# Channels-first inputs in place of transposes, and gate products interleaved with the last projection

**Profiler page.** One profiled execution on the slowest core, in us unless ns is written; L12 is line 12 of the kernel. 1 busy time (PEld: TensorE's weight loads), 2 busy tenths in 40 slices (PEclk: granted clock), 3 DMA queues, 4 the chain that ended last, 5 costly groups with the idle time before them and its releaser, 6 DMA issues.

```text
span 1236.8 us, 29004 instructions
## 1 busy us (share of the span) xinstructions
PE 1174.6 (95%) x9216; PEld 962.2 (78%) x9216; DVE 860.6 (70%) x2801; ACT 671.4 (54%) x2041; POOL 574.1 (46%) x921
## 2 busy tenths in 40 slices
PE   0799999999999999999999999999999999999886
PEld 0688888888888888888888888888888888887654
DVE  2445567676877767687777768677776867776876
ACT  2265555555555555555555555555555655566333
POOL 2353564555364365536436553643555364363330
PEclk9899999999999999999999999999999999999988
DMA  8222223222322222332222233222222322221220
GB/s 277 55 57 61 52 54 88 51 64 70 78 64 67 65 55 63 77 78 67 64 65 57 64 75 78 68 64 64 58 66 72 78 66 60 62 58 47 56 64 29
DMA packets 79160, 85.45 MB, mean 69 GB/s; under 512 B 12706, under 2 KB 66082, under 8 KB 78754
## 3 DMA queue, kind: packets, MB, share of 16 engines
q1 hardware_dynamic: 79012, 83.59, 26.8%
HBM read 20.35 MB, written 4.19 MB: 20 GB/s over the span
## 4 chain that ended last, share of the span: by engine, by line
PE 92%; DVE 2%; POOL 1%; ACT 1%; issue 1%; DMA 0%; SPq 0%; POOLq 0%; DVEq 0%; ACTq 0%
PE bank L582 15%; PE bank L555 10%; PE y_bank L634 9%; PE bank L592 8%; PE bank L611 7%; PE bank L563 7%; PE bank L622 5%; PE bank L726 5%; PE bank L603 4%; PE bank L547 4%; PE bank L699 3%; PE bank L601 3%; PE bank L714 3%; PE bank L658 2%; PE bank L624 2%; PE bank L675 2%
## 5 line engine op out<-in xcount | busy, mean ns | idle before, releaser
L517 POOL TENSOR_SCALAR probs<-probs,row_inv 128x128 f32<-128x128 f32 (+1 forms) x512 | 212.1, 435 | 428.0 <-DVE row_inv L928 426.5
L778 ACT ACTIVATE probs<-scores,neg_max 128x128 f32<-128x128 f32 (+1 forms) x512 | 226.7, 451 | 101.3 <-DVE neg_max L920 90.3
L936 DVE TENSOR_REDUCE m_max<-bank 128x2 f32<-128x512 f32 x256 | 162.3, 682 | 53.1 <-PE bank L699 53.1
L510 POOL TENSOR_TENSOR qk_rot<-qk_rot,rope_sin 128x512 f32<-128x512 f32 x128 | 163.3, 1282 | 51.9 <-DVE rope_sin L911 51.7
L920 DVE CUSTOM_DVE_ANT_0 scores<-bank,mask_s 128x128 f32<-128x128 f32 (+1 forms) x512 | 151.4, 351 | 37.5 <-PE bank L603 37.4
L836 ACT ACTIVATE m_probs<-bank 128x512 f32<-128x512 f32 x256 | 136.1, 598 | 64.5 <-PE bank L714 64.3
L910 DVE TENSOR_TENSOR qk_rot<-bank,rope_s 128x512 f32<-128x512 f32 x128 | 88.3, 690 | 100.5 <-PE bank L582 99.9
L789 ACT ACTIVATE probs_t<-bank 128x384 f32<-128x384 f32 x256 | 110.6, 489 | 47.8 <-PE bank L611 47.8
L533 POOL TENSOR_TENSOR q_inv<-q_ss,power 128x4 f32<-128x4 f32 x128 | 128.4, 1033 | 10.1 <-DVE q_ss L1026 10.1
L634 PE MATMUL y_bank<-wout_s,o_t 128*128 128x256 f32 x512 | 129.6, 386 | 0.0
L582 PE MATMUL bank<-x_t_high,wqkv_high 128*128 128x256 f32 x512 | 114.5, 305 | 1.5 <-DVE x_t_low L884 1.5
(11 more groups left out here) (152 smaller groups left out, 2346.7 us busy)
## 6 DMA issues: line engine op xcount, KB each, us to landing
qk_t<-qk_rot SPq DMA_DIRECT2D x256, 128.0 KB, 2.5
fk_parts<-fk_high SPq DMA_DIRECT2D x128, 64.0 KB, 2.1
fq_parts<-fq_high SPq DMA_DIRECT2D x128, 64.0 KB, 2.1
x_in<-in_x SPq DMA_DIRECT2D x16, 256.0 KB, 3.0
z<-in_x SPq DMA_DIRECT2D x16, 256.0 KB, 2.9
c_in<-in_ctx_in SPq DMA_DIRECT2D x16, 256.0 KB, 3.0
fk_parts<-fk_low SPq DMA_DIRECT2D x64, 64.0 KB, 2.1
fq_parts<-fq_low SPq DMA_DIRECT2D x64, 64.0 KB, 2.1
```

The source lines that it names most:

```text
L510: nc.gpsimd.tensor_tensor(tile, tile, rope_sin[n % 2][:, :], ALU.add).then_inc(rot_done, 1)
L517: ins = nc.gpsimd.tensor_scalar(tile, tile, row_inv[:, n % STAT_SLOTS, t:t + 1], 1.0, ALU.mult, ALU.mult)
L778: ins = nc.scalar.activation(probs[:, n % P_SLOTS, lo:hi], scores[:, n % S_SLOTS, lo:hi], ACT.Exp, bias=neg_max[:, at, t:t + 1], scale=-1. ...
L936: nc.vector.tensor_reduce(m_max[:, quad % 2, at:at + 2], both(ring.bank("m_scores", b, m)), AX.X, ALU.max, negate=True).then_inc(m_max_don ...
```

**Timings so far.**

| | before |
|---|---|
| time, median of 3 | 1236.07 us |
| profiled execution: its own time / span of the trace | 1238.56 us / 1236.8 us |
| TensorE busy | 1174.6 us (95%), 9216 products |
| VectorE busy | 860.6 us (70%) |
| ScalarE busy | 671.4 us (54%) |
| GpSimd busy | 574.1 us (46%) |
| TensorE's idle time ahead of its first product | 34.0 us |
| mean busy share of the DMA engines | 26.8% (the main queue's packets) |

**Computes.**

```python
# x, ctx: (16, 256, 256)
x = layernorm(x + local_attention(x))        # 16 heads of 64, window 128, one block back, rotary
x = layernorm(x + cross_attention(x, ctx))   # one head of 256
# mixture of heads, 16 heads of 16
h = attention(normalised_q(x), k(x), v(x))   # (16, 256, 256), heads side by side
gates = softmax(h @ Wr.T + br)               # 15 routed heads
routed = gates * top3_mask(gates) * 3
sw = softmax(h @ Ws.T + bs)                  # 2 weights
total = (2 * sw[..., 0:1] * sw).sum(-1) + (2 * sw[..., 1:2] * routed).sum(-1)
x = layernorm(x + (h * total) @ Wp.T + bp)
```

**Patch.** The host gives x a second time, and the context only, as (batch, channel, token). The kernel loads these into x_in and c_t with channels on the partitions. The steps xT and cT no longer exist on TensorE and take no bank; ScalarE and VectorE split x from x_in, and c_t is filled by the transfer, after step xv of the batch row before. The step gate of TensorE is gone as a place of its own: inside ffn, each product of 17 columns is followed by the one of 256 columns with the same stationary operand. ScalarE gets a new copy of the projection from its bank into out_s, which sum3 reads. Every number in PLACES and LATER is new; of PLACES the steps that the text speaks of are shown, and declarations are left out.

```diff
@@ -59,86 +59,87 @@
-    "xT": (2197.67,),
-    "unit": (2206.08, 2211.53, 2214.76, 2225.78, 2231.54, 2245.21, 2245.76, 2255.25, 2266.84, 2267.93, 2274.96,
...
-    "cT": (2302.46,),
...
-    "hT": (2586.46,),
-    "gate": (2594.6,),
-    "factor": (2609.22,),
-    "sum3": (2614.64,),
-    "ffn": (2617.76,),
-    "norm3": (2662.25,),
...
+    "cT": (-176.42,),
+    "xT": (-56.33,),
+    "unit": (-48.82, -47.3, -32.37, -19.24, -18.68, -17.45, -7.47, -2.57, 3.56, 4.45, 6.22, 20.24),
...
+    "hT": (340.42,),
...
+    "gate": (350.18,),
+    "factor": (359.49,),
+    "ffn": (370.61,),
+    "sum3": (371.39,),
+    "norm3": (503.71,),
@@ -159,8 +160,10 @@
         return [(name, b, 2 * i), (name, b, 2 * i + 1)]
     if name == "m_scores" or name == "m_again":
         return [(name, b, 2 * i), (name, b, 2 * i + 1)]
-    if name in ("xT", "cT", "x1T", "x2T", "fqT", "hT", "unit", "values", "xk", "xv", "xq", "fq", "fk", "fv",
-                "cross_scores", "cross_turn", "cross_values", "m_turn", "m_values", "m_back", "gate", "ffn"):
+    if name == "ffn":
+        return [("gate", b, 0), step]
+    if name in ("x1T", "x2T", "fqT", "hT", "unit", "values", "xk", "xv", "xq", "fq", "fk", "fv",
+                "cross_scores", "cross_turn", "cross_values", "m_turn", "m_values", "m_back"):
         return [step]
     return []
@@ -319,9 +321,9 @@
                 if unit in PLAIN:
                     return v1_done, b * len(PLAIN) + PLAIN.index(unit) + 1
                 return halves_done, b * len(TURNS) + TURNS.index(unit) + 1
-            per_batch = {"xT": (x_low_done, 1), "scores": (mask_done, H1),
+            per_batch = {"scores": (mask_done, H1),
                          "turn": (turned_done, H1), "values": (o_t_done, PAIRS),
-                         "cT": (c_t_done, 1), "xk": (xk_done, 1), "xv": (xv_done, 1), "x1T": (x1_t_done, 1),
+                         "xk": (xk_done, 1), "xv": (xv_done, 1), "x1T": (x1_t_done, 1),
                          "xq": (xq_done, 1), "cross_scores": (cross_exp_done, 1), "cross_turn": (cross_turned, 1),
                          "cross_values": (z_done[1], 1), "x2T": (x2_t_done, 1), "fq": (fq_sum_done, 1),
                          "fk": (fk_low_done, 1), "fv": (fv_done, 1), "fqT": (fq_low_done, 1),
@@ -342,6 +344,9 @@
         def by_head(tile):
             return tile[:, :, :].rearrange("p t (h d) -> p t h d", d=D3)
+
+        def columns(source, b):
+            return source[b].rearrange("(k p) n -> p k n", p=P)
         qk_flat = qk_t[:, :, :, :, :].rearrange("p s i j n -> p (s i j n)")
@@ -354,7 +359,7 @@
             def _(sp):
                 for staged, k, at, n in pieces:
                     sp.dma_start(staged, w_qkv[k * P:(k + 1) * P, at:at + n]).then_inc(w_qkv_loaded, 16)
-                sp.dma_start(x_in[:, :, :], x[0].rearrange("(t p) c -> p t c", p=P)).then_inc(x_loaded, 16)
+                sp.dma_start(x_in[:, :, :], columns(x_cols, 0)).then_inc(x_loaded, 16)
                 for dst, src in ((ident[:, :], identity), (rope_s[:, :, :, :], rope), (mask_s[:, :], mask)):
                     sp.dma_start(dst, src).then_inc(tables_loaded, 16)
                 sp.dma_start(temp_s[:, :], temperature.partition_broadcast(P)).then_inc(w_loaded, 16)
@@ -368,7 +373,7 @@
                 for tile, v in zip(column.values(), (xbq, xbk, fbk)):
                     sp.dma_start(tile[:, :], v).then_inc(w_loaded, 16)
                 sp.dma_start(x1, x[0].rearrange("(t p) c -> p t c", p=P)).then_inc(x_again_loaded, 16)
-                sp.dma_start(c_in[:, :, :], ctx_in[0].rearrange("(t p) c -> p t c", p=P)).then_inc(c_loaded, 16)
+                sp.dma_start(c_t[:, :, :], columns(ctx_cols, 0)).then_inc(c_loaded, 16)
                 sp.wait_ge(setup_ones, 1)
                 sp.dma_start(fk_parts[P // 2 - 1:P:P // 2, :, :].bitcast(F32).rearrange("p s n -> p (s n)"), ones)\
                     .then_inc(ones_stacked, 16)
@@ -443,11 +448,11 @@
                 for name, b, i in order["sync"]:
                     if name == "xT" and b + 1 < B:
-                        sp.wait_ge(*ring.is_ready("xT", b, 0))
-                        sp.dma_start(x_in[:, :, :], rows(x, b + 1)).then_inc(x_loaded, 16)
+                        sp.wait_ge(x_low_done, b + 1)
+                        sp.dma_start(x_in[:, :, :], columns(x_cols, b + 1)).then_inc(x_loaded, 16)
                     elif name == "cT" and b + 1 < B:
-                        sp.wait_ge(*ring.is_ready("cT", b, 0))
-                        sp.dma_start(c_in[:, :, :], rows(ctx_in, b + 1)).then_inc(c_loaded, 16)
+                        sp.wait_ge(*ring.is_ready("xv", b, 0))
+                        sp.dma_start(c_t[:, :, :], columns(ctx_cols, b + 1)).then_inc(c_loaded, 16)
                     elif name == "z2" and b + 1 < B:
                         sp.wait_ge(*ring.is_ready("x1T", b, 0))
                         sp.wait_ge(z_done[1], b + 1)
@@ -566,10 +571,7 @@
                 for step in order["tensor"]:
                     name, b, i = step
-                    if name == "xT":
-                        pe.wait_ge(x_loaded, (b + 1) * 16)
-                        transposed(step, x_in)
-                    elif name == "unit":
+                    if name == "unit":
                         pe.wait_ge(x_high_done, b + 1)
                         pe.wait_ge(x_low_done, b + 1)
                         bank = ring.take(pe, *step)
@@ -638,11 +640,8 @@
                     elif name == "x1T":
                         pe.wait_ge(layer_done[0], b + 1)
                         transposed(step, x1)
-                    elif name == "cT":
+                    elif name == "xk":
                         pe.wait_ge(c_loaded, (b + 1) * 16)
-                        transposed(step, c_in)
-                    elif name == "xk":
-                        pe.wait_ge(c_t_done, b + 1)
                         by_column(step, c_t, square["xwk"])
                     elif name == "xv":
                         by_row(step, c_t, square["xwv"], C)
@@ -737,11 +736,19 @@
                     elif name == "hT":
                         pe.wait_ge(h_rows_done, (b + 1) * QUADS)
                         transposed(step, h_rows)
-                    elif name == "gate":
+                    elif name == "ffn":
+
                         pe.wait_ge(h_t_done, b + 1)
-                        by_row(step, h_t, gate_ws, NG)
-                    elif name == "ffn":
-                        by_row(step, h_t, square["fwp"], C)
+                        logits, bank = ring.take(pe, "gate", b, 0), ring.take(pe, *step)
+                        for t in range(T):
+                            for k in range(KC):
+                                rows, first, last = h_t[:, k, t * P:(t + 1) * P], k == 0, k == KC - 1
+                                gate = nc.tensor.matmul(logits[:, t * C:t * C + NG], rows, gate_ws[:, k, :],
+                                                        start=first, stop=last)
+                                ins = nc.tensor.matmul(bank[:, t * C:(t + 1) * C], rows, square["fwp"][:, k, :],
+                                                       start=first, stop=last)
+                        gate.then_inc(ring.filled("gate", b, 0), 1)
+                        ins.then_inc(ring.filled(*step), 1)
             @block.scalar
             def _(act):
@@ -761,7 +768,8 @@
                     if name == "xT":
                         if b:
                             act.wait_ge(*ring.is_ready("unit", b - 1, len(UNITS) - 1))
-                        copy(flat(x_t_high), step, x_high_done)
+                        act.wait_ge(x_loaded, (b + 1) * 16)
+                        nc.scalar.activation(flat(x_t_high), flat(x_in), ACT.Copy).then_inc(x_high_done, 1)
                     elif name == "unit" and UNITS[i] in PLAIN:
                         _, t, c = UNITS[i]
                         if b:
@@ -793,10 +801,6 @@
                         if b * PAIRS + i >= O_SLOTS:
                             act.wait_ge(y_ready, b * PAIRS + i + 1 - O_SLOTS)
                         nc.scalar.activation(o_t[:, i % O_SLOTS, :], ring.bank(*step)[:, 0:N], ACT.Copy).then_inc(o_t_done, 1)
-                    elif name == "cT":
-                        if b:
-                            act.wait_ge(*ring.is_ready("xv", b - 1, 0))
-                        copy(flat(c_t), step, c_t_done)
                     elif name == "xk":
                         if b:
                             act.wait_ge(*ring.is_ready("cross_scores", b - 1, 0))
@@ -845,6 +849,12 @@
                         if b:
                             act.wait_ge(*ring.is_ready("ffn", b - 1, 0))
                         copy(flat(h_t), step, h_t_done)
+                    elif name == "ffn":
+                        act.wait_ge(*ring.is_ready(*step))
+                        if b:
+                            act.wait_ge(out_stored, b * 16)
```

(109 more changed lines are left out.)

**Outcome.** Run time stayed within half a per cent, down by 0.42%.

The kernel after takes 1230.91 us (median of 6 runs, 1228.44 to 1231.99) against 1235.8 us before on the same chip: ratio 0.9958, 95% interval 0.9947 to 0.9969. It is 4.9 us faster, not the 15 us of the forecast.

What follows compares the result with a forecast made beforehand. The prediction took TensorE to bound the kernel: 1236.1 us, less 14.1 for transposes, less 1 at the start, plus 2 for the bare gate at the end, less 2 for reordered fill and drain, gives 1221 us; range 1212 to 1230.

Steps and rivals of the forecast that it cites:

- 14.1 us of transposes: On TensorE, eight input transposes a batch go: 2 x 0.44 x 16 = 14.1 us less, all on the path.
- 1 us at the start: At the kernel's start, the first batch's four transposes run at a lower clock: perhaps 1 us more gained.
- the bare gate: At the end, the last batch's softmax and top-3 on VectorE lose their cover: up to 3.4 us, 2 taken.
- the new order: In fill and drain, reordering may shift 2 to 5 us either way; 2 us taken in favour.
- TensorE bounds the kernel: Between 200 and 600 us TensorE is always busy, so steady time falls only by what its own work shrinks.
- Alternating gate and projection: In TensorE's ffn, alternation is priced at nothing: 680 ns per pair in either order.
- ScalarE's copy is even: ScalarE swaps the copy of c_t for one of the projection, at no net cost.
- the inputs' terms: Gains from the removed input transposes: 14.1 us on TensorE's path and perhaps 1 us more at the start.
- The strongest way to the other side: TensorE waits over 1 us a batch, at single buffers or a bank ScalarE frees: 1240 us; slower has chance 0.06.

**Why the prediction was wrong.**

The time was forecast at 1221 us (1212 to 1230), from 1236.1 us less 14.1 us of transposes, less 1 us at the start, plus 2 us at the end for the bare gate, less 2 us for the new order. It came out at 1230.91 us, 4.9 us faster (ratio 0.9958, interval 0.9947 to 0.9969). The direction was right; the gain was a third of the forecast.

**The main cause: the new order of TensorE's list, forecast to give 2 us, costs part of what the transposes gave.** With the same code and the old order, a steady batch row takes 71.17 us; with the new order it takes 71.41 us, TensorE busy all the time in both and at the granted clock of 1.00. With the channels-first inputs alone in the old order a steady batch row took 71.16 us; against that, the new order costs 11 x 0.25 = 2.7 us over eleven batch rows (785.5 us for 782.8), and some 1.9 us more went in fill and drain. The kernel with these inputs alone took 1224.7 us (ratio 0.9902, interval 0.9879 to 0.9924), a gain of 12 us.

**The mechanism in the steady part: changes of the array's layout.** TensorE's products use its array in four layouts: all of it (full), two row tiles of 64 rows, two column tiles of 64 columns, or four column tiles of 32. Moving three steps of TensorE in the kernel before by less than 1 us each in its table of places, so that the layout changes 31 times per batch row instead of 25, made it 1250.6 us (ratio 1.0111, interval 1.009 to 1.0132) without a single added product: 1.17 us per batch row, 0.19 us per change. The new order has 27 changes. Where the extra time lies can be read from the traces: the distance from each pass to the next start, summed by layout over nine steady batch rows, in us per batch row, with the number of unbroken stretches of that layout:

| kernel | changes | full | two row tiles | two column tiles | four column tiles | pitch |
|---|---|---|---|---|---|---|
| before | 25 | 51.38 (8) | 10.82 (9) | 5.80 (4) | 4.00 (4) | 72.01 |
| inputs alone, old order | 25 | 50.55 (8) | 10.80 (9) | 5.80 (4) | 4.00 (4) | 71.16 |
| all new code, old order | 25 | 50.57 (8) | 10.79 (9) | 5.80 (4) | 4.00 (4) | 71.17 |
| after | 27 | 50.44 (8) | 11.01 (10) | 5.95 (5) | 4.00 (4) | 71.41 |
| before with six more changes | 31 | 51.98 (11) | 11.39 (12) | 5.80 (4) | 4.00 (4) | 73.17 |

The products of each layout are the same in all five, but for the eight transposes, which are full. The transposes give their 0.8 us. Against the same code in the old order, the kernel after has one stretch of row tiles more, which costs 0.22 us, and one of two column tiles more, 0.15 us; its eight full stretches, which begin with other steps, are 0.14 us shorter, in sum 0.24 us. The six added changes are three full and three row-tiled stretches more, 0.59 and 0.57 us. The column-tiled values show it in the chain. Before, 16 passes stand together and take 1.45 us:

```profile
502.92 0.58 PE bank L622 x4
503.50 0.22 PE bank L624 x4
503.72 0.43 PE bank L622 x4
504.15 0.22 PE bank L624 x4
504.37 1.00 PE bank L726 x16
```

After, one of the four such stretches is split into two of eight passes, which take 0.80 us each: 1.60 us for 1.45 us. Here is one of them, and behind it four row-tiled passes alone, which take 0.43 us where four inside a row-tiled stretch (L698) take 0.23 us:

```profile
506.99 0.23 PE bank L698 x4
...
507.88 0.58 PE bank L624 x4
508.46 0.22 PE bank L626 x4
508.68 1.00 PE bank L725 x16
509.68 0.43 PE bank L713 x4
```

The Trainium skill, "TensorEngine Tiling (Array Packing)", Key Properties, says that changing the tiling mode drains the TensorE; the traces agree in that each change costs time, 0.15 to 0.22 us per added stretch. Two attempts to take changes out of the new order ended in new waits (1281.8 and 1274.1 us), so the time of a kernel with the new order and fewer changes was not measured.

Point by point:

- *TensorE bounds the kernel, so time falls by what its own work shrinks.* The bound was right, before and after. The step that failed is that work was taken as a sum of passes, each with a fixed price. A pass costs what its neighbours make it cost: the eight passes of the cross-attention scores took 1.92 us behind row-tiled products and 1.73 us behind full ones. The new order was seen in the diff, and judged for waits and for fill and drain, not for what stands beside what.
- *The transposes are worth 0.44 us each four, 14.1 us in all, and not the 20.6 us of their busy time.* Right. The inputs alone took 13.3 us off the span (1236.8 to 1223.5) and 0.85 us off each batch row, against 0.87 us forecast. With the 1 us at the start the forecast for them was 15.1 us, 1.8 us more.
- *The start gives 1 us more.* Nearly: the first product that writes v began at 40.7 us instead of 41.6.
- *Alternating gate and projection is worth nothing.* Right: with the gate's passes in a block at the same place the pitch was the same 71.41 us, and the 16 passes took 2.62 us either way. The price under it was off: the gate's eight passes were taken at 0.99 us, and 0.19 us of that was the change of layout ahead of them; behind full products they took 0.80 us.
- *The last gate's chain is bare at the end, 2 us.* Right, in size too: 2.1 us lay between the last product and the last sum, and from the first of the 16 passes of gate and projection to that sum it took 7.55 us instead of 5.26 us, 2.3 us more. Put back in a block, they took 6.22 us.
- *The new order gives 2 us in fill and drain.* Wrong, and the largest miss. Eleven pitches subtracted, fill and drain took 444.7 us before and 444.7 us after, where the inputs alone in the old order left 440.7 us. Of the 4.0 us, 2.1 us are the bare gate (7.55 us against 5.45 us with the inputs alone). Of the other 1.9 us, some 1.2 us (5 x 0.24, an estimate) would be the order's price in the other five batch rows. The clock may have a part: ahead of its last step TensorE was busy for 17.7 us at the granted clock of 0.50 in this trace, and for 14.1 us with the inputs alone. No run separates the two, so the cause of the 1.9 us stays open.
- *ScalarE's copy is even.* Right in the steady part (71.16 and 71.17 us without and with the new code, in the old order). At the end it runs beside the gate's chain; with the gate in a block it stands in the chain for 0.6 us.

In spans, from the inputs alone to the kernel after: 6.7 us, of which 2.7 us is the order in the steady part, 2.1 us the bare gate and 1.9 us the rest of fill and drain. The forecast had 2 us for the gate and 2 us in favour for the order, so the order's term missed by 6.6 us (4.6 us of cost for 2 us of gain) and the inputs' terms by 1.8 us. The profiled executions carry some noise: those of the kernel after took 1228.44 to 1231.99 us, and the last of these is the profiled one. The strongest way to the other side, new waits in the steady part, didn't come about: TensorE was busy for the whole 400 us from 200 to 600 us.

**What to carry to other kernels.**

When TensorE is busy throughout and a diff reorders its steps, count how often full, row-tiled and column-tiled products follow each other, before and after: here each added stretch cost 0.15 to 0.22 us, and "100% busy" doesn't show it. Price removed products by the distance between starts (0.44 us for four transposes), not by summed busy time (20.6 us against 14 us here), and look at what stands ahead of the ones you measure. And an order tuned as a whole has no free moves: shifting one step by 4 us, to save 0.19 us, cost 3.1 us per batch row, by all signs since another engine reads in its own fixed order.

**What the hardware showed that I had not expected.**

- Six changes of layout, no other work: 1.17 us per batch row, 14 us of the kernel.
- A wait of TensorE of 1.8 us was followed by a granted clock of 0.50, the level of 1.2 GHz, after 1.00 (2.4 GHz): four transposes behind row-tiled products took 1.04 us, and 0.59 us elsewhere in the same trace at 1.00. So the wait cost more than its length.
- Eight gate passes of 17 columns and eight of 256 took 2.62 us in two blocks and 2.62 us alternated: with a weight load for every pass, a wide neighbour doesn't make the narrow one free.
